# A graph attention layer over edge counts: one sweep over transposed counts in place of three sweeps

### What is the reference?

```python
h = x @ W + bias
s_src, s_dst = h @ a[:F], h @ a[F:]
e = leaky_relu(s_src[src] + s_dst[dst], 0.2)
e = exp(e - max(e))
rowsum = segment_sum(e, src, N) + 1e-08
h_prime = segment_sum(e[:, None] * h[dst], src, N) / rowsum[:, None] + x
x = layernorm(x + elu(layernorm(h_prime) * gamma + beta))
```

### What does the change do?

- The counts are stored as 13 pairs of blocks, with the two nodes of a pair side by side in bytes (256 bytes for 250 nodes). In the last layer a transposing DMA of two-byte elements loads one pair (128 x 6400 bytes) already turned; even bytes belong to one block and odd bytes to the other. There are 26 blocks of this kind, the last two with 63 and 62 rows.
- One sweep runs over all 3125 columns. All 25 row sums (129 columns each) stay in the eight PSUM banks; the first region is split over two banks. The weighted counts are made in two halves (13 and 12 blocks wide); the running maximum is one operation per block and stands ahead of them.
- The weights `W3 a` and `W3`'s bias terms are formed early in the kernel, so that `h` is no longer made in feature order: the round h3 and its transposes go, the node terms and node features come straight from `xT`. The node terms are formed twice (in the order of rows and of pairs), and the attention row comes last.
- In the build, one store per pair follows the last unit, and the x blocks of the pair are loaded behind it; the staging buffers are cleared as before, each with 6400 bytes per partition.

Core of the diff:

```diff
-        c_stage = [tile([128, H, P], U8) for _ in range(2)]
+        c_stage = [x3_whole[:, :, :].rearrange("p h d -> p (h d)")[:, k * H * 64:(k + 1) * H * 64].bitcast(U8).rearrange("p (h l) -> p h l", l=CP) for k in range(2)]
...
-        c_dram = nc.dram_tensor("counts", [H, 128, N], U8, kind="Internal").ap()
+        c_dram = nc.dram_tensor("counts", [GT, 128, H * CP], U8, kind="Internal").ap()
...
+                    sp.wait_ge(unit_out, p * UNITS + units_of(blocks))
+                    sp.dma_start(c_dram[bass.ds(p, 1)].rearrange("a p f -> p (a f)"),
+                                 c_stage[qp].rearrange("p a b -> p (a b)")).then_inc(c_stored[qp], 16)
                     for k in range(blocks):
-                        b = p * 2 + k
-                        sp.wait_ge(unit_out, p * UNITS + (UNITS // 2 + 1 if k == 0 and blocks == 2 else units_of(blocks)))
-                        sp.dma_start(xb[qp][k][:], x_in[bass.ds(b * P, P), :]).then_inc(xb_loaded[qp], 16)
-                        sp.dma_start(c_dram[bass.ds(b, 1)].rearrange("a p f -> p (a f)"),
-                                     c_stage[k].rearrange("p a b -> p (a b)")).then_inc(c_stored[k], 16)
+                        sp.dma_start(xb[qp][k][:], x_in[bass.ds((p * 2 + k) * P, P), :]).then_inc(xb_loaded[qp], 16)
...
+                def turned_counts(p, qp, blocks):
+                    if not isinstance(p, int) or p > 1:
+                        sp.wait_ge(c3_used, p - 1)
+                    sp.dma_start_transpose(c3[qp].bitcast(F16),
+                                           c_dram[bass.ds(p, 1)].rearrange("a p f -> p (a f)").bitcast(F16)).then_inc(c3_loaded[qp], 16)
...
# TensorE
-            linear("h3", [(W3[:], xT)])
...
             def node_terms(q, c0, cw):
                 for j, b in enumerate(BLOCKS[q]):
-                    last = nc.tensor.matmul(acc[0:P, q, 2 * j:2 * j + 2], hidden[:, 0, b * P:(b + 1) * P], A3[:],
-                                            start=True, stop=True)
+                    nc.tensor.matmul(acc[0:P, q, 2 * j:2 * j + 2], xT[:, b * P:(b + 1) * P], WA[:], start=True, stop=True)
+                for j, b in enumerate(BLOCKS2[q]):
+                    last = nc.tensor.matmul(acc[0:pair_rows(b), q, 8 + 2 * j:10 + 2 * j], xT[:, pair_nodes(b)], WA[:], start=True, stop=True)
...
-            linear("arow", [(A3S[:], hidden[:, 0])])
-            to_nodes("hnode", hidden[:, 0])
+            fill("hnode", pair_features)
+            linear("arow", [(WAS[:], xT)])
...
+                def body(p, qp, blocks):
+                    for par in range(2):
+                        b = p * 2 + par
+                        rows = block_rows(p, par)
...
+                        for k, order in enumerate((list(range(1, 13)) + [0], list(range(13, H)))):
+                            pe.wait_ge(e3_ready[k], b + 1)
+                            for h in order:
+                                for bank, o, d0, d1 in sum_regions(h):
+                                    last = nc.tensor.matmul(acc[0:P, bank, o:o + d1 - d0], e3[par][0:rows, h, :],
+                                                            hN[0:rows, bass.ds(b, 1), d0:d1].rearrange("p a d -> p (a d)"),
+                                                            start=first and o == 0, stop=final, skip_group_check=True)
...
# VectorE
+                def products(p, par, c):
...
+                    for k in range(2):
+                        dve.wait_ge(relu_ready, b * 2 + (k + 1))
+                        last = nc.vector.scalar_tensor_tensor(out=e3[par][0:rows, HALF[k], :], in0=relu3[par][0:rows, HALF[k], :],
+                                                              scalar=kj[0:rows, b:b + 1], in1=c[0:rows, HALF[k], 0:P, par],
+                                                              op0=ALU.add, op1=ALU.mult)
+                        last.then_inc(e3_ready[k], 1)
...
+                def largest(p, par, c):
...
+                    last = nc.vector.scalar_tensor_tensor(out=r, in0=c[0:rows, :, 0:P, par], scalar=sp_[0:rows, b:b + 1], in1=r,
+                                                          op0=ALU.min, op1=ALU.max)
...
+                    dve.wait_ge(c3_loaded[qp], p // 2 * 16 + 16 if isinstance(p, int) else (p - qp) * 8 + 16)
+                    for par in range(2):
+                        for step in (largest, products):
+                            step(p, par, c)
...
-                link(nc.vector.tensor_scalar(urow, smax, 0.5, -BIG, ALU.is_lt, ALU.mult))
-                link(nc.vector.scalar_tensor_tensor(out=smax, in0=smax, scalar=s(15), in1=urow, op0=ALU.mult, op1=ALU.add))
-                link(nc.vector.tensor_tensor_reduce(urow, smax, arow, 1.0, -2.0 * BIG, ALU.add, ALU.max, s(2)))
+                link(nc.vector.tensor_tensor_reduce(scaled_row, smax, scaled_row, 1.0, 0.0, ALU.add, ALU.max, s(2)))
...
-                    last = nc.vector.scalar_tensor_tensor(out=x3[:, b, :], in0=raw3[:, b, 0:D], scalar=rows[:, b:b + 1],
-                                                          in1=x[:, b, :], op0=ALU.mult, op1=ALU.add)
+                        last = nc.vector.scalar_tensor_tensor(out=x3[:, h, d0:d1], in0=acc[0:P, bank, o:o + d1 - d0], scalar=rows[:, h:h + 1],
+                                                              in1=x[:, h, d0:d1], op0=ALU.mult, op1=ALU.add)
```

More of the change, by code:

```diff
@@ L57, in gnn_stack @@
     KEYMAX = 26
+    CP = 256
     KEY0 = 1000.0
@@ L154, in gnn_stack @@
         at[0] = 0
-        cb = [tile([128, QB, N], U8) for _ in range(2)]
+        cb = [tile([128, 2, H, CP], U8) for _ in range(2)]
         x16 = [tile([P, H, D], F16) for _ in range(2)]
         at[0] = 0
[L161 to L173, removed]
+        NB2 = 2 * GT
+        BLOCKS2 = [list(range(q * QB, min(NB2, (q + 1) * QB))) for q in range(NQ)]
+        HALF = (slice(0, 13), slice(13, H))
+        relu3 = [tile([P, H, P]) for _ in range(2)]
+        hN = tile([P, NB2, D + 2])
+        c3 = [tile([128, H, CP], U8) for _ in range(2)]
+        e3 = [tile([P, H, P]) for _ in range(2)]
+        assert len(BLOCKS2[-1]) == 2
         arow = hidden[0:P, 1, :]
         urow = aggT[0:P, :]
+        scaled_row = normT[0:P, :]
         smax = yT[0:P, :]
+        turned_w3, wide_b3, diag_b3 = normT[:, 0:D], normT[:, D:2 * D], normT[:, 2 * D:3 * D]
         sd = small[0:P, 32:32 + H]
[L178 to L183, removed]
+        sdp = x3[:, 2, 32:32 + NB2]
+        bj = x3[:, 0, 0:NB2]
+        vj = x3[:, 0, 32:32 + NB2]
+        kj = x3[:, 1, 0:NB2]
+        nkj = x3[:, 1, 32:32 + NB2]
+        evj = x3[:, 2, 0:NB2]
+        sp_ = x3[:, 1, 64:64 + NB2]
         at[0] = 0
@@ L257, in gnn_stack @@
         l3_ready = sem("l3_ready")
-        c3_loaded = [sem(f"c3_loaded{k}") for k in range(4)]
-        c3_mm = [sem(f"c3_mm{k}") for k in range(2)]
+        w3_turned = sem("w3_turned")
+        w3_out = sem("w3_out")
+        wa_mm = sem("wa_mm")
+        wa_ready = sem("wa_ready")
+        c3_loaded = [sem(f"c3_loaded{k}") for k in range(2)]
+        c3_used = sem("c3_used")
         e3_ready = [sem(f"e3_ready{k}") for k in range(2)]
-        piece_max = [sem(f"piece_max{k}") for k in range(2)]
+        row_max = sem("row_max")
         relu_ready = sem("relu_ready")
@@ L406, in gnn_stack, with pair_nodes, pair_rows, block_rows @@
         assert PAIRS % 2 == 0 and UNITS % 2 == 1 and BATCHES % 2 == 0 and max(n for _, n in batches_of(2)) == KEYMAX
[L408 to L417, removed]
+        def pair_nodes(b):
+            first = b // 2 * GD * P + b % 2
+            return slice(first, min(N, first - b % 2 + GD * P), 2)
+        def pair_rows(b):
+            return len(range(*pair_nodes(b).indices(N)))
+        def block_rows(p, par):
+            return pair_rows(2 * p + par) if last_block(p) else P
+        def sum_regions(h):
+            if h:
+                return [((h - 1) // 3, (h - 1) % 3 * (D + 1), 0, D + 1)]
+            return [(0, 3 * (D + 1), 0, P), (1, 3 * (D + 1), P, D + 1)]
         block = ctx.enter_context(nc.Block())
@@ L654, in _ @@
             pe.wait_ge(first_out, NQ)
+            pe.wait_ge(loaded, 16 * len(loads))
+            nc.tensor.transpose(acc[:, 7, 0:D], W3[:], ident[:]).then_inc(w3_turned, 1)
+            pe.wait_ge(w3_out, 1)
+            nc.tensor.matmul(acc[:, 7, 0:2], turned_w3, A3[:], start=True, stop=True)
+            nc.tensor.matmul(acc[:, 7, 2:4], wide_b3, A3[:], start=True, stop=True)
+            nc.tensor.matmul(acc[:, 7, D:2 * D], ones[:], diag_b3, start=True, stop=True).then_inc(wa_mm, 1)
+            pe.wait_ge(wa_ready, 1)
             n = 0
@@ L791, in node_terms, with pair_features @@
                 return last
             fill("s3", node_terms)
-            linear("arow", [(A3S[:], hidden[:, 0])])
-            to_nodes("hnode", hidden[:, 0])
+            def pair_features(q, c0, cw):
+                for j, b in enumerate(BLOCKS2[q]):
```

(150 more changed lines are left out.)

142 lines of the change are left out of this document (45 added, 97 removed).

### What did one profiled run look like?

The page is one execution under the profiler, slowest core; times in us unless marked ns, Lnnn a source line. Parts: engine busy times, 40 slices in busy tenths (PEclk is TensorE's granted clock), DMA queues, the critical chain, the costliest instruction groups (busy, mean ns, idle before and its releaser), DMA issues.

```text
span 1045.0 us, 19671 instructions
## 1 busy us (share of the span) xinstructions
PE 840.9 (80%) x7290; PEld 617.5 (59%) x7290; DVE 719.2 (69%) x1256; ACT 437.9 (42%) x783; POOL 25.1 (2%) x27
## 2 busy tenths in 40 slices
PE   2003799999999999996998699997999999999240
PEld 1003777777777777764544444545689888888130
DVE  3939978888888888867301700127599899799983
ACT  1502666666666666652100400112444444444151
POOL 1140100000000000000000000000000000000000
PEclk9556799999999999998999899998899999999755
DMA  3220101000000000005152134000011111111002
GB/s 105 68 67 0 37 20 38 37 36 18 36 36 36 36 36 18 35 23 200 62 182 74 68 123 138 23 0 1 2 44 54 47 45 49 40 50 34 2 1 61
DMA packets 38059, 51.71 MB, mean 49 GB/s; under 512 B 7067, under 2 KB 27387, under 8 KB 37882
## 3 DMA queue, kind: packets, MB, share of 16 engines
q1 hardware_dynamic: 35930, 48.55, 14.3%
q0 software_dynamic: 2080, 2.51, 0.9%
HBM read 39.42 MB, written 11.61 MB: 49 GB/s over the span
## 4 chain that ended last, share of the span: by engine, by line
issue 43%; PE 37%; DVE 13%; ACT 4%; POOL 1%; DMA 1%; ACTq 0%; DVEq 0%; POOLq 0%; SPq 0%
PE acc L691 12%; PE acc L679 7%; PE acc L715 7%; PE acc L628 6%; PE acc L718 3%; DVE hidden L1145 3%; ACT arena L973 2%; DVE stats L1093 1%; POOL arena L521 1%; DVE arena L1237 1%; PE acc L651 1%; DVE x L1466 1%; PE acc L604 1%; PE acc L611 1%; DVE mv L1080 1%
## 5 line engine op out<-in xcount | busy, mean ns | idle before, releaser
L715 PE MATMUL acc<-arena 128*128 128x100 f16 x1563 | 158.7, 216 | 18.8 <-ACT arena L973 9.7
L828 PE MATMUL acc<-arena 125*125 (+1 forms) x1250 | 162.2, 280 | 10.1 <-DVE arena L1438 8.2
L715 PEld LDWEIGHTS acc<-arena 128*128 128x128 f16 x1563 | 134.2, 100 | 43.2 <-issue 17.6
L828 PEld LDWEIGHTS acc<-arena 125*125 125x125 f32 x1250 | 145.0, 187 | 21.3 <-issue 15.4
L718 PE MATMUL acc<-arena 128*128 128x50 f16 x1563 | 152.0, 191 | 0.0
L691 PE MATMUL acc<-arena 125*128 125x500 f32 (+1 forms) x350 | 147.6, 543 | 1.7 <-DMA arena<-in_x 1.2
L718 PEld LDWEIGHTS acc<-arena 128*128 128x128 f16 x1563 | 130.8, 98 | 24.3 <-issue 23.1
L1025 ACT ACTIVATE arena<-aggT,x 125x1000 f32<-125x1000 f32 (+1 forms) x75 | 94.0, 1258 | 97.5 <-DVE arena L1438 97.5
L628 PE MATMUL acc<-arena 125*128 125x500 fp8e4 (+1 forms) x700 | 133.5, 351 | 0.0
L1438 DVE SCALAR_TENSOR_TENSOR arena<-arena,x,acc 125x750 f32<-125x750 f32 (+1 forms) x100 | 102.3, 1023 | 23.3 <-ACT arena L1025 20.7
L1237 DVE TENSOR_TENSOR arena<-arena 128x2560 f16<-128x2560 f16 (+1 forms) x75 | 116.3, 1551 | 0.0
(11 more groups left out here) (200 smaller groups left out, 1015.6 us busy)
## 6 DMA issues: line engine op xcount, KB each, us to landing
arena<-counts SPq DMA_DIRECT2D x12, 1562.5 KB, 6.7
counts<-arena SPq DMA_DIRECT2D x25, 390.6 KB, 2.9
arena<-counts SPq DMA_DIRECT2D x50, 125.0 KB, 2.1
arena<-counts SPq DMA_DIRECT2D x25, 140.6 KB, 2.2
x<-in_x SPq DMA_DIRECT2D x1, 1562.5 KB
arena<-in_x SPq DMA_DIRECT2D x25, 62.5 KB
normT<-inverse_degrees SPq DMA_DIRECT2D x1, 1562.5 KB, 6.7
out_x<-x SPq DMA_DIRECT2D x1, 1562.5 KB
```

What stands on the lines that cost most here:

```text
L715: nc.tensor.matmul(acc[:, bank, o:o + GW], lo[:, jj, :, c], kk[:, 0:2, jj, :, c].rearrange("p w (l h) -> p l w h", h=H), start=True, stop= ...
L828: last = nc.tensor.matmul(acc[0:P, a, o * (D + 1):(o + 1) * (D + 1)], e3[ph % 2][:, c:c + P], hN[:, bass.ds(b, 1), 0:D + 1].rearrange("p a ...
```

### How long did it take before?

| what | value |
|---|---|
| time, median of 3 runs | 1048.84 us (1046.88 to 1051.29) |
| the profiled execution's own time | 1046.85 us |
| its span | 1045.0 us |
| TensorE matmul busy | 840.9 us (80%) |
| TensorE weight load busy (overlaps matmul) | 617.5 us (59%) |
| VectorE busy | 719.2 us (69%) |
| ScalarE busy | 437.9 us (42%) |
| GpSimd busy | 25.1 us (2%) |
| granted TensorE clock, mean over the span | 0.914 |
| a block of counts stored, 390.6 KB, from issue to landing | 2.9 us |

### What happened to the run time?

The edit cost 0.88% of the run time.

The kernel after takes 1057.54 us (median of 4 runs, 1056.01 to 1059.18), beside 1047.86 us before (1046.44 to 1051.29): a ratio of 1.0088, 95% interval 1.0054 to 1.0121. It became slower by 10 us where 25 us were to be gained (1023 us forecast). The profiled execution has a span of 1057.2 us, against 1045.0.

A forecast was written before the change was run, and what follows sets the result against it. VectorE was taken to bound the last layer; 1048.8 - 24 (sweep) - 5 (behind it) + 2 (ahead of it) + 2 (build) = about 1024 us. Predicted 1023 us, 8 times in 10 between 1006 and 1045.

The forecast's parts named there:

- x blocks are loaded behind a store twice as large: In the build: x loads queue behind the doubled store; together with GpSimd's doubled clearing about 2 us more.
- The clearing: In the build: GpSimd clears twice the bytes, 5.3 us becoming about 11; with the x loads about 2 us more.
- The sweep: Last layer, bound by VectorE: 26 blocks at 7.1 us take 186 us, 188 with markers, against 212: 24 us less.
- The single durations: VectorE's operations per block of the sweep: one maximum 3.47 us, two products 1.90 and 1.77 us, 7.1 us together.
- The markers: In the last layer's sweep: they bring the 26 blocks from 186 us to 188.
- TensorE's 52 instructions of a block: In the sweep: 26 products of two instructions each take 6.6 us, just inside VectorE's 7.1.
- The start of the last layer: Ahead of the sweep: one linear round goes, node terms double, attention row comes after node features; estimated 2 us more.
- The end of the layer: Behind the sweep: the 1.8 and 3.5 us operations on the maximum go, 5 us less.
- The rival named for the slow side: Last layer: transposing loads at 22 us each, over 14.2 per pair, stretch the sweep about 85 us; slower overall 0.14.

### Why was the prediction wrong?

**The main cause.** The forecast was 1023 us; 1057.54 us were measured, beside 1047.86 before. The kernel after is slower because, in the build of the counts, each pair's two x blocks are loaded behind a store of counts that is now 800 KB, and land after TensorE wants them. TensorE waits 18.8 us in 13 places (1.2 us in one place before), and 5 of these waits are followed by products at half clock; the products are busy 10 us more in all. With the x blocks loaded ahead of the store, and nothing else moved (both kernels with plain loads of the counts in the last layer), the kernel took 1026.17 us in place of 1053.17: 27.0 us, against the 10 us by which the change lost. The order was not tried with the transposing loads, but the waits in question are the same with both kinds of load (18.6 and 18.8 us, 13 each).

**The step that failed** is "x blocks are loaded behind a store twice as large", which together with the doubled clearing was put at about 2 us. The build took 32.8 us more; with the x blocks ahead of the store (and plain loads in the last layer) it took 4.2 us more. The place of the loads was named, but its price was put down without setting the landing against the moment of need, and the clock behind a wait was put at nothing. TensorE wants x 4.4 us after the store is issued (at 198.79 us, for a store at 194.41); x lands after 5.6 us. A delay of a transfer that lies 1.2 us past its need is paid in each pair, and here again in the clock. Where the store in front had 390.6 KB (the kernel before, with only the order of each x block and its store turned round), one of 12 pairs waited, 0.5 us, and the kernel took 1053.06 us beside 1048.21: the order alone is not enough.

The Trainium skill, in "DMA: Bandwidth & Descriptors", section "Queues, rings and completion order", says that the descriptors of one issuing engine are consumed in ring order on each DMA engine and that a semaphore's increment lands only after the earlier writes there. The traces agree: behind 800 KB the x blocks of 62.5 KB each are there 5.6 us after the store was issued, with the store itself at a median of 4.2 us; with the x blocks ahead of it TensorE waits 1.5 us in all.

**The clearing** of the staging buffers lasts as forecast, 10.80 us in place of 5.34, and ScalarE's first copy stands behind it. From the timeline after:

```profile
103.69 10.80 POOL L549 MEMSET x<- 128x6400 uint8 x2 [32.73 <-DVE flag_i L1156]
...
114.52 0.58 ACT L888 COPY xT<-acc 128x500 f32<-128x500 f32 x1 [15.30 <-POOL x L549]
```

Counted from VectorE's last operation before it (`flag_i`), that copy starts 5.4 us later than before. The clearing as a whole costs 5.7 us there: with it moved to the kernel's start, the stretch from VectorE's first operation on the edges to the end of the build takes 403.3 us in place of 409.0 (both with plain loads and the x blocks first). What the doubling adds is not measured by itself; in the kernel before the same stretch takes 406.7 us, so that all the build's changes but the late x blocks come to 2.3 us, about what was set down.

**The sweep** was forecast with the right mechanism, VectorE as its bound, and a gain that was too small: 24 us less, measured 32.2 less (180.1 us in place of 188 forecast). VectorE's operations in the sweep after, by shape (count, busy time, mean ns), and one block from the start of its maximum to the next, with TensorE's sums of a block (timeline):

```profile
L1412 DVE SCALAR_TENSOR_TENSOR yT<-arena,x,yT 125x3125 f32<-125x3125 fp8e4 x24 | 83.2, 3466 | 2.8 <-ACT x L975 2.8
L1402 DVE SCALAR_TENSOR_TENSOR arena<-arena,x 125x1625 f32<-125x1625 f32 x24 | 45.7, 1904 | 0.0
L1402 DVE SCALAR_TENSOR_TENSOR arena<-arena,x 125x1500 f32<-125x1500 f32 x24 | 42.6, 1774 | 0.0
```

```profile
956.56 3.47 DVE L1412 SCALAR_TENSOR_TENSOR yT<-arena,x,yT 125x3125 f32<-125x3125 fp8e4 x1
...
959.95 3.60 DVE L1402 SCALAR_TENSOR_TENSOR arena<-arena,x 125x1625 f32<-125x1625 f32 x2
...
962.01 5.98 PE L820 MATMUL acc<-arena 125*125 x52 [0.98 <-DVE arena L1402]
...
963.46 3.47 DVE L1412 SCALAR_TENSOR_TENSOR yT<-arena,x,yT 125x3125 f32<-125x3125 fp8e4 x1
```

The single durations, taken from two shapes of before, were right within 4 ns (3.47, 1.90 and 1.77 us forecast). But a block takes 6.90 us from start to start, where the three durations sum to 7.14: an operation's recorded duration overlaps the next by some 0.08 us (the maximum that starts at 956.56 lasts 3.47 us, the next operation starts at 959.95), so that sums of durations are too long here. The kernel before showed it: its two passes sum to 204.8 us and the waits to 23.3, together 228, over sweeps that lasted 212.2. The forecast took the 212 as it was measured, which 204.8 and 0.2 us for each of 100 pieces do not give, and the new sweep as a sum of durations. The markers, put at 2 us, cost nothing that shows. TensorE's 52 instructions of a block took 5.98 us, inside VectorE's 6.90, as argued.

**The start of the last layer** was put at 2 us more and took 11.4 us more. The second set of node terms is the cause: in a kernel that leaves it out (plain loads, x blocks first; one execution) the stretch from the third layer's end to VectorE's first pass took 27.7 us in place of 38.5. The 2 us were an estimate without rows. 102 instructions of two columns in place of 50 took 18.7 us in place of 5.6: at the old price of each they would have taken 11.4, and the rest is the clock, whose granted share over 769 to 784.5 us was 0.50.

**The end of the layer** was to be 5 us shorter and was 1.4. The two operations on the maximum did go, but TensorE's last block, on 62 rows, took 10.70 us at half clock, and the output rows waited for it. With plain loads of the counts that block took 5.98 us in the profiled execution, and 5.97 us passed from the sweep to the first output row in place of 11.2: the forecast 5 us, when the clock allows. In the other four profiled executions with the new sweep it did not.

**The rival named for the slow side**, transposing loads too slow for 14.2 us a pair, did not happen: their median is 5.3 us and no wait of VectorE names them. With plain loads the sweep lasted the same 180.1 us.

With plain loads and the x blocks ahead of the store, the kernel took 1026.17 us, near the 1023 us forecast, but by luck, through errors that cancel: the sweep gave 8 us more than forecast, while the start of the layer took 9 to 10 us more and the end gave 4 us less.

### What carries over to other kernels?

In this case a small load that an engine needs at a fixed moment belonged ahead of a large store on the same queue. When a store is made larger or moved, compare the landing of what stands behind it with the moment of need, since a miss by 1.2 us is paid on every turn of the loop. Price a stretch of TensorE's small products, and what follows any wait of TensorE, at both levels of the clock. A change that touches the layout of data for its last reader has to be priced at the writer too.

### What did the hardware show that was not expected?

- Two-column products (128 x 125 weights) keep TensorE's record busy (15.50 of 15.50 us over 769 to 784.5 us), yet the granted clock there was 0.50, that is 1.2 of 2.4 GHz. The first slow group of eight came after 24 products in the kernel after, after 32 with plain loads. In the kernel before, 50 of them took 5.6 us at a granted clock of 0.99, and over the 3.4 us right behind them, the start of the attention row, it was 0.52.
- The last block of the sweep, on 62 rows, fell to half clock in the kernel after (10.70 us) and not in the run with plain loads (5.98 us), with the same wait of 0.92 us ahead of it; it was slow in four of five profiled executions, and what decides it stays open.
- GpSimd's clearing at the kernel's start stopped VectorE's `tensor_scalar` operations for its whole 10.8 us (25 of them took 15.82 us in place of 5.07, one of them 11.30 us beside a median of 0.27), while the one-hot `tensor_tensor` operations of the build ran beside the late clearing at their usual 0.67 and 1.48 us. The Trainium skill, "SBUF — State Buffer", section "Who interferes with whom", states this: a `tensor_scalar` can, where its operands allow it, take the port pair that VectorE shares with GpSimd, whoever comes first holds it for a whole instruction, and a `tensor_tensor` with both inputs in SBUF contends with GpSimd's reads and not with its writes. Both traces agree.
